# First attention of a two-layer block: three score banks used as a ring, and the outputs turned in a bank of the maxima

## The chip, the cores and the metric

One core of one Trainium2 chip runs the whole program. The metric is the device time of one execution in microseconds (us). Engines: TensorE (PE; its weight loads are listed apart as PEld), VectorE (DVE), ScalarE (ACT), GpSimd (POOL) and SyncE (SP), each with its own in-order queue; they wait for each other on semaphores. PSUM, where TensorE writes, has eight banks of 128 x 512 fp32 here: `banks[0]` to `banks[3]`, and `pair_banks[0]` and `[1]` of two banks each.

## What is computed

A two-layer block over x of shape (2, 1024, 128): attention, a mixture of experts, a second attention of another kind, a dense feed-forward, each on a layer-normed x and added to it. The change touches the first attention only, 16 heads of size 8 that share one key and one value head:

```python
def _L0_attn_ref(x, Wq, Wk, Wv):
    q = (x @ Wq.T).reshape(B, S, NH, DK).transpose(0, 2, 1, 3)
    k = x @ Wk.T
    v = x @ Wv.T
    dist = jnp.einsum('bhqd,bkd->bhqk', q, k) * scale
    dist = jax.nn.softmax(dist, axis=-1)
    att = jnp.einsum('bhqk,bkd->bhqd', dist, v)
```

## The kernel before

The first attention is cut into 16 units: 4 chunks of 512 queries times 4 groups of 4 heads. Each engine's program is a list written out by hand; nothing reorders it.

A softmax needs the maximum over all 1024 keys before the exponential, so the work is done twice. **Maxima**: for one head and 128 queries two matmuls write 128 x 1024 scores into one pair of banks (`maximum`, L482), and DVE reduces them to one column (`reduce`, L783). There are 16 such items in a unit, and they run ahead: during unit u the items of unit u + 1 from its ninth on and the first eight of unit u + 2 are made (`EARLY = 8`). The two pairs alternate, so item n waits for the reduction of item n - 2. GpSimd splits the negated maxima into three bf16 numbers (`parts`), TensorE turns them (`negated`, L537), ACT copies them (L677), and SP writes them by DMA as rows into the query operand, so that the second matmul yields score minus maximum at once. **Scores**: for each of 8 key tiles `kt` and 4 heads `h` one matmul (`scores`, L496) writes 128 keys x 512 queries, ACT takes the exponential (L670), and `values` (L505) multiplies by the values, in halves of 256 query columns and in column tiles, into `banks[2]`.

One key tile step on TensorE is: score 0, half a maximum, score 1, half a maximum, values of the step before (first half), score 2, half a maximum, score 3, half a maximum, values (second half). A key tile step thus feeds four exponentials and two reductions. I call a score, half maximum, score, half maximum, values half a **half step**; a unit has 16.

At the unit's end `result` (ACT, L683) copies `banks[2]` after the exponentials of kt 0 of the next unit, `outputs` (L548) turns the copy back with 4 transposes, and `add_result` (DVE, L791 to L797) divides and adds to x. `MIDDLE` puts one further piece of work into each of the units 0 to 7 (a query, key or value projection or the turning of a normed chunk); units 0 and 1 also hold statistics and normalising of a chunk on DVE.

Before the change scores use two banks, and everything else shares `banks[3]`:

```python
def score_bank(u, h):
    if u == UNITS - 1 and h >= 2:
        return pair_banks[h - 2][:, 1, :]
    return banks[h % 2][:, :]
...
elif not (u == 0 and kt == 0 and h < 2):
    pe.wait_ge(s_exp, u * EXPS + HG * kt + h - 1)
```

So a score waits for the exponential two before it; only the last unit, where no maxima are left, has four banks (L496 with output pair).

Of the kernel before, what the change touches and what calls it, by code (L numbers as in the profile page):

```python
# [22 lines left out]
P = 128  # L23
# [349 lines left out]
def first_attention(nc, ctx, sb, sem, b, norms, norm_banks, banks, pair_banks, split_ops, router_products, w_up,  # L373
# [36 lines left out]
    s_ot, s_recip, s_ratio, s_added = sem("s_ot"), sem("s_recip"), sem("s_ratio"), sem("s_added")  # L410
    neg_bank = banks[3][:, :].bitcast(BF16)
# [15 lines left out]

    def item(n):
# [11 lines left out]

    def score_bank(u, h):

        if u == UNITS - 1 and h >= 2:
            return pair_banks[h - 2][:, 1, :]
        return banks[h % 2][:, :]


    def tensor(pe):
# [21 lines left out]
        def maximum(n, half):  # L470

            u, t, h = item(n)
            if half == 0:
                if u == 0:
                    pe.wait_ge(s_first, h % SLOTS + 1)
                else:
                    pe.wait_ge(s_copied[u // GROUPS], COPIES)
                pe.wait_ge(s_k, CHUNKS if u >= UNITS // 2 else 2)
                if n >= 2:
                    pe.wait_ge(s_red, n - 1)  # L480
            first_key = (u // (UNITS // 2)) * SEQ + half * CH
            mm = nc.tensor.matmul(pair_banks[n % 2][:, half, :], query_rows(u, h, MROW)[:, P * t:P * (t + 1)],  # L482
                                  k_op[row_tile(h, MROW), first_key:first_key + CH], start=True, stop=True)
            if half:
                mm.then_inc(s_mx, 1)

        def scores(u, kt, h):

            if u == UNITS - 1 and (kt or h >= 2):

                if kt:
                    pe.wait_ge(s_exp, u * EXPS + HG * (kt - 1) + h + 1)
            elif not (u == 0 and kt == 0 and h < 2):
                pe.wait_ge(s_exp, u * EXPS + HG * kt + h - 1)
            key = (u // (UNITS // 2)) * SEQ + P * kt
            nc.tensor.matmul(score_bank(u, h), k_op[row_tile(h, KROWS), key:key + P], query_rows(u, h, KROWS),  # L496
                             start=True, stop=True).then_inc(s_sc, 1)
# [24 lines left out]
        def perform(task):  # L522
            name, n = task
            if name == "query":
                project_q(n, banks[3])
            elif name == "turn":
                norm.tensor(pe, n, [banks[3], banks[3]])
            elif name == "key":
                project_k(n, banks[3])
            else:  # L530
                project_v(n, banks[3])

        def negated(u):

            pe.wait_ge(s_nparts, u + 1)
            for t in range(TPC):
                mm = nc.tensor.transpose(neg_bank[0:MARKS * HG, P * t:P * (t + 1)],  # L537
                                         neg_parts[:, t, :, :, :].rearrange("p r n s -> p (r n s)"), ident16[:])
            mm.then_inc(s_nt, 1)

        def outputs(u):

            pe.wait_ge(s_pvcopy, u + 1)
            pe.wait_ge(s_ncopied, min(u + 2, UNITS))
            if u == UNITS - 1:
                pe.wait_ge(s_ratio, u)
            for t in range(TPC):
                mm = nc.tensor.transpose(banks[3][:, P * t:P * (t + 1)], pv_sb[:, P * t:P * (t + 1)], ident[:])  # L548
            mm.then_inc(s_ot, 1)

        def unit(u):

            last = u == UNITS - 1
            if last:
                pe.wait_ge(s_red, UNITS * MAXES)

            def part_of_maximum(kt, n):
                n, half = MAXES * (u + 1) + EARLY + 2 * kt + n // 2, n % 2
                if n < UNITS * MAXES:
                    maximum(n, half)  # L560

            def part_of_values(kt, half):
                if kt:
                    if kt == 1 and u and half == 0:
                        pe.wait_ge(s_pvcopy, u)
                    values(u, kt - 1, half)
                elif u:
                    values(u - 1, KT - 1, half)

            for kt in range(KT):  # L570
                if kt == 0:
                    pe.wait_ge(s_ndma, NDMA * (u + 1))
                scores(u, kt, 0)
# [41 lines left out]
        negated(0)  # L615
# [4 lines left out]
        pe.wait_ge(s_qrest, 1)  # L620
        for u in range(UNITS):
            unit(u)
# [5 lines left out]
    def scalar(act):  # L628
# [36 lines left out]
        def exponentials(u, kt):  # L665
            for h in range(HG):
                act.wait_ge(s_sc, u * EXPS + HG * kt + h + 1)
                if h == 0 and not (u == 0 and kt < 2):
                    act.wait_ge(s_pv, u * KT + kt - 1)
                nc.scalar.activation(probs[:, 2 * (kt % 2) + h // 2, h % 2, :], score_bank(u, h), ACT.Exp,  # L670
                                     scale=SCALE0 / COPIES0).then_inc(s_exp, 1)

        def negated(u):
            act.wait_ge(s_nt, u + 1)
            if u:
                act.wait_ge(s_ndma, NDMA * u)
            nc.scalar.activation(neg_t[:, :], neg_bank[0:MARKS * HG, 0:CH], ACT.Copy).then_inc(s_ncopied, 1)  # L677

        def result(u):
            act.wait_ge(s_pv, KT * (u + 1))  # L680
            if u:
                act.wait_ge(s_ot, u)
            nc.scalar.activation(pv_sb, banks[2][:, :], ACT.Copy).then_inc(s_pvcopy, 1)  # L683

        def perform(task):
            name, n = task
            if name == "query":
                high_q(n, banks[3])
            elif name == "turn":
                norm.scalar_copy(act, n, [banks[3], banks[3]])  # L690
            elif name == "key":
                high_k(n, banks[3])
            else:
                copy_v(n, banks[3])
# [8 lines left out]
        def unit(u):  # L703
            last = u == UNITS - 1
            for kt in range(KT):
                exponentials(u, kt)
# [4 lines left out]
                if kt == 4 and u in MIDDLE:  # L711
                    perform(MIDDLE[u])
                if kt == 6 and not last:
                    negated(u + 1)
                    if u in MIDDLE:
                        perform_second(MIDDLE[u])
# [28 lines left out]
        negated(0)  # L745
# [5 lines left out]
    def vector(dve):  # L751
# [28 lines left out]
        def reduce(n):  # L780
            u, t, h = item(n)
            dve.wait_ge(s_mx, n + 1)
            nc.vector.tensor_reduce(tops[:, u, t, h:h + 1], pair_banks[n % 2][:, :, :], axis=AX.XY,  # L783
                                    op=ALU.max).then_inc(s_red, 1)

        def add_result(u):

            c, g = divmod(u, GROUPS)
            bank = banks[3][:, :].rearrange("p (t h d) -> p t h d", t=TPC, h=HG)
            dve.wait_ge(s_ot, u + 1)  # L790
# [3 lines left out]
                                    recip[:, :, :].unsqueeze(3).to_broadcast([P, TPC, HG, DH0]), ALU.mult).then_inc(s_ratio, 1)  # L794
            dve.wait_ge(s_ratio, u + 1)
# [3 lines left out]
        def step(u):  # L799

            for k in range(MAXES):
# [6 lines left out]
                if k == 5 and u:  # L808
                    add_result(u - 1)
                if k == 7 and u in NORM_UNIT:  # L810
                    norm.normalise(dve, NORM_UNIT[u])
                if k == 10 and u in MIDDLE:
                    name, c = MIDDLE[u]
                    if name == "query":
                        rest_q(c, banks[3])
                    elif name == "key":
                        rest_k(c, banks[3])
# [34 lines left out]
    def gpsimd(pool):  # L852
# [5 lines left out]
        def parts(u):  # L858
# [4 lines left out]
            pool.wait_ge(s_red, MAXES * (u + 1))  # L863
# [820 lines left out]
```

## Time and profile before

| what | value |
|---|---|
| median of 3 runs | 957.7 us (956.85 to 957.71) |
| the profiled execution's own time | 953.49 us |
| its span, first to last instruction | 951.5 us |
| mean granted TensorE clock | 0.974 |
| PE, DVE, ACT busy over the span | 904.0, 651.4, 589.1 us |
| first attention | from the start to about 408 us |

The span is that of one profiled execution, which took 4.2 us less than the median of the timed runs. Busy time of PE is modelled: it fills waits between pipelined matmuls, so it doesn't say that TensorE is the limit of a stage. The part that the change touches ends near 408 us; what follows starts where it ends.

### The profile page before, as it was taken

What the parts mean: (1) busy time and instruction counts of PE and PEld (TensorE: products, weight loads), DVE (VectorE), ACT (ScalarE), POOL (GpSimd) and SP (SyncE); (2) the same over time, 40 slices, a digit from 0 to 9 for tenths busy, and PEclk for the clock granted to TensorE, in tenths of its full rate; (3) what the DMA queues carried; (4) which work ended last, traced back from release to release, by engine and by line L of the source; (5) the groups of instructions that cost most, each with busy time, mean ns of one, the idle gap of its engine ahead of it and who ended that gap; (6) DMA issues with size and microseconds to landing.
All of it is one profiled execution on the core that took longest, in us unless ns stands there. A gap on an engine that the chain in (4) does not pass through costs nothing.

```text
span 951.5 us, 16205 instructions
## 1 busy us (share of the span) xinstructions
PE 904.0 (95%) x6172; PEld 415.9 (44%) x6172; DVE 651.4 (68%) x1129; ACT 589.1 (62%) x1019; POOL 85.9 (9%) x141
## 2 busy tenths in 40 slices
PE   5799999999999999989999999999999999999997
PEld 2122322232322223268888883333333733333396
DVE  6999889988899997347566557655555375565533
ACT  3078888878888888942223336776766366676722
POOL 1000000000000001112323320000000000000000
PEclk8589999999999999989999999999999999999999
DMA  1301101000100100201111573420630125000001
GB/s 55 40 1 24 18 10 28 8 1 16 28 2 2 36 2 2 93 1 41 44 51 34 88 101 51 51 34 9 81 45 1 34 29 72 1 1 1 1 1 45
DMA packets 33435, 28.05 MB, mean 29 GB/s; under 512 B 3856, under 2 KB 32976, under 8 KB 33360
## 3 DMA queue, kind: packets, MB, share of 16 engines
q1 hardware_dynamic: 29400, 23.42, 13.8%
q10 hardware_dynamic: 3960, 3.61, 2.5%
q8 instruction: 50, 0.82, 0.4%
q14 instruction: 25, 0.20, 0.1%
HBM read 9.52 MB, written 1.05 MB: 11 GB/s over the span
## 4 chain that ended last, share of the span: by engine, by line
PE 50%; ACT 2%; DVE 2%; issue 1%; DMA 1%; ACTq 0%; DVEq 0%
PE bank L1283 14%; PE pair L1011 9%; PE pair L1265 7%; PE bank L1023 5%; PE bank L1235 4%; PE bank L1292 4%; PE bank L1331 3%; PE bank L204 2%; PE bank L1563 1%; PE pair L1549 1%; ACT probs L1361 1%; DMA first_arena<-parts 1%; ACT work L1376 0%; PE bank L310 0%; DVE work L1612 0%
## 5 line engine op out<-in xcount | busy, mean ns | idle before, releaser
L783 DVE TENSOR_REDUCE tops<-pair 128x1 f32<-128x1024 f32 x256 | 305.0, 1221 | 34.4 <-PE pair L482 28.1
L670 ACT ACTIVATE probs<-bank 128x512 f32<-128x512 f32 x496 | 268.6, 594 | 67.4 <-PE bank L496 63.5
L1361 ACT ACTIVATE probs<-pair 128x1024 f32<-128x1024 f32 x192 | 150.9, 811 | 73.6 <-PE pair L1265 73.2
L496 PE MATMUL bank<-first_arena,k_op 59*128 59x512 bf16 x464 | 160.6, 386 | 12.6 <-DMA first_arena<-neg_t 8.0
L482 PE MATMUL pair<-k_op,first_arena 56*128 56x512 bf16 x480 | 167.1, 394 | 3.6 <-DMA first_arena<-parts 1.5
L505 PE MATMUL bank<-probs,v_op 128*32 128x256 f32 x2048 | 165.1, 395 | 2.1 <-ACT probs L670 0.4
L1283 PE MATMUL bank<-probs,v_sb 128*64 128x512 f32 (+3 forms) x768 | 165.5, 511 | 0.0
L496 PEld LDWEIGHTS bank<-first_arena,k_op 59*128 59x128 bf16 x464 | 39.8, 93 | 143.2 <-ACT probs L670 113.5
L1449 DVE TENSOR_SCALAR probs<-probs 128x1024 f32<-128x1024 f32 (+3 forms) x160 | 84.7, 529 | 23.8 <-ACT probs L1361 23.0
L1011 PE MATMUL pair<-x_parts,w_parts 128*128 128x512 f32 x384 | 99.9, 409 | 1.1 <-DVE work L1090 1.1
L1055 ACT ACTIVATE work<-pair 128x512 f32<-128x512 f32 x64 | 37.8, 598 | 100.3 <-PE pair L1011 97.0
L1444 DVE SCALAR_TENSOR_TENSOR probs<-probs,tri 128x256 f32<-128x256 f32 x128 | 54.7, 427 | 62.7 <-ACT probs L1361 61.0
L1011 PEld LDWEIGHTS pair<-x_parts,w_parts 128*128 128x128 f32 x384 | 71.4, 192 | 17.1 <-issue 1.9
L1090 DVE TENSOR_TENSOR work<-work,pair 128x512 f32<-128x512 f32 x64 | 43.2, 686 | 50.9 <-ACT work L1055 50.8
L505 PEld LDWEIGHTS bank<-probs,v_op 128*32 128x32 f32 x2048 | 40.6, 108 | 78.2 <-issue 65.7
L1283 PEld LDWEIGHTS bank<-probs,v_sb 128*64 128x64 f32 x768 | 38.2, 134 | 61.1 <-issue 43.7
L1023 PEld LDWEIGHTS bank<-w_down,work 128*128 128x128 f32 x512 | 62.5, 193 | 4.2 <-issue 1.8
L1023 PE MATMUL bank<-w_down,work 128*128 128x128 f32 x512 | 62.7, 276 | 1.4 <-DVE x L1099 1.4
L1265 PE MATMUL pair<-first_arena 96*128 96x512 bf16 (+1 forms) x192 | 47.4, 329 | 0.3 <-ACT probs L1361 0.3
L1265 PE MATMUL pair<-second_arena 96*128 96x512 bf16 (+1 forms) x192 | 47.6, 329 | 0.0
L482 PEld LDWEIGHTS pair<-k_op,first_arena 56*128 56x128 bf16 x480 | 39.9, 93 | 12.1 <-issue 9.7
L1099 DVE SCALAR_TENSOR_TENSOR x<-bank,router_combine,x 128x128 f32<-128x128 f32 x128 | 35.9, 344 | 11.7 <-PE bank L1023 11.6
(141 smaller groups left out, 788.4 us busy)
## 6 DMA issues: line engine op xcount, KB each, us to landing
second_arena<-parts SPq DMA_DIRECT2D x48, 128.0 KB, 4.3
first_arena<-parts SPq DMA_DIRECT2D x49, 64.0 KB
first_arena<-parts ACTq DMA_DIRECT2D x24, 128.0 KB, 4.9
first_arena<-parts SPq DMA_DIRECT2D x24, 128.0 KB, 4.4
w_up<-gate_w SPq DMA_DIRECT2D x16, 128.0 KB, 2.5
w_up<-up_w SPq DMA_DIRECT2D x16, 128.0 KB, 2.5
w_down<-down_w SPq DMA_DIRECT2D x16, 128.0 KB, 2.6
x<-x_in SPq DMA_DIRECT2D x4, 256.0 KB, 3.2
```

The lines of the kernel that those rows point to most:

```text
L482: mm = nc.tensor.matmul(pair_banks[n % 2][:, half, :], query_rows(u, h, MROW)[:, P * t:P * (t + 1)], k_op[row_tile(h, MROW), first_key:fir ...
L496: nc.tensor.matmul(score_bank(u, h), k_op[row_tile(h, KROWS), key:key + P], query_rows(u, h, KROWS), start=True, stop=True).then_inc(s_sc, 1)
L505: mm = nc.tensor.matmul(banks[2][32 * h:32 * h + 32, cols], v_op[:, tile, :], probs[:, 2 * (kt % 2) + h // 2, h % 2, cols], start=(kt == 0 ...
L670: nc.scalar.activation(probs[:, 2 * (kt % 2) + h // 2, h % 2, :], score_bank(u, h), ACT.Exp, scale=SCALE0 / COPIES0).then_inc(s_exp, 1)
L783: nc.vector.tensor_reduce(tops[:, u, t, h:h + 1], pair_banks[n % 2][:, :, :], axis=AX.XY, op=ALU.max).then_inc(s_red, 1)
L1011: mm = nc.tensor.matmul(pair_banks[f][:, m, :], split.w[:, v % 2, wp, DFF0 * m + P * f:DFF0 * m + P * (f + 1)], split.x[:, xp, CH * c:CH * ...
L1023: mm = nc.tensor.matmul(banks[k % 2][:, P * t:P * (t + 1)], hidden[:, k % 2, f, P * t:P * (t + 1)], w_down[:, v % 2, f, :], start=(f == 0) ...
L1265: mm = nc.tensor.matmul(pair_banks[i % 2][:, h, q0:CH], op[:, 1, head, P * kt:P * (kt + 1)], op[:, 0, head, CH * c + q0:CH * (c + 1)], sta ...
L1283: mm = nc.tensor.matmul(banks[c][DV1 * h:DV1 * (h + 1), q0:CH], v_sb[:, kt, DV1 * h:DV1 * (h + 1)], probs[:, i % 4, h, q0:CH], start=(kt = ...
L1361: nc.scalar.activation(probs[:, i % 4, :, q0:CH], pair_banks[i % 2][:, :, q0:CH], ACT.Square, bias=1.0, scale=0.25).then_inc(s_square, 1)
L1444: mm = nc.vector.scalar_tensor_tensor(out=diagonal, in0=diagonal, scalar=1.0, in1=tri[:].unsqueeze(1).to_broadcast([P, 2, P]), op0=ALU.add ...
L1449: mm = nc.vector.tensor_scalar(tile[:, :, q0:CH], tile[:, :, q0:CH], 1.0, None, ALU.add)
```

## The change

- Scores take `banks[0]`, `banks[1]` and `banks[3]` in turn, a ring of three. The list `ring` is worked out when the program is built; besides the scores it holds the unit's projection or turning (`"task"`) and the turned negated maxima (`"negated"`) as elements with a turn of their own. Each element waits for the reader of the element three turns back (`wait_for_bank`). The last unit uses the ring as well, not the four banks.
- The transposes of `outputs` go to the second half of the pair of banks whose turn it is among the maxima, and take a turn of their own there; `turn_of_maximum` counts past them. The last unit's go to `banks[2]`. The semaphores `s_ot` and `s_ratio` are gone; `s_mx` and `s_red` count these too.
- Places: the projection's matmul stays ahead of kt 4, its first ACT read moves from behind the exponentials of kt 4 to ahead of them, its DVE read from behind the unit's item 10 to behind item 7, and its second ACT read to behind kt 5. `outputs` moves from behind kt 1 to behind kt 2. The negated maxima's ACT copy, and with it the DMA of the rows, moves from behind the exponentials of kt 6 to ahead of them. Normalising moves from item 7 to item 9.
- The values stay in halves of 256 columns, as they were; no matmul, exponential or reduction is added or removed.

```diff
+    TASK_AT, NEG_AT, OUTPUT_AFTER = 4, 6, 5
+    score_banks = (banks[0], banks[1], banks[3])
+    ring = []
+    for u in range(UNITS):
+        for kt in range(KT):
+            if kt == TASK_AT and u in MIDDLE:
+                ring.append(("task", u))
+            if kt == NEG_AT and u + 1 < UNITS:
+                ring.append(("negated", u + 1))
+            ring += [("score", EXPS * u + HG * kt + h) for h in range(HG)]
+    turn_of = {entry: e for e, entry in enumerate(ring)}
...
+    def turn_of_maximum(n):
+        u, k = divmod(n - MAXES - EARLY, MAXES)
+        return n + max(0, u - 1) + (1 if u >= 1 and k > OUTPUT_AFTER else 0)
...
+        def wait_for_bank(kind, n):
+            turn = turn_of[kind, n] - len(score_banks)
+            if turn < 0:
+                return
+            reader, m = ring[turn]
+            if reader == "score":
+                pe.wait_ge(s_exp, m + 1)
+            elif reader == "negated":
+                pe.wait_ge(s_ncopied, m + 1)
+            else:
+                consumed(MIDDLE[m])
...
         def outputs(u):
+            turn = turn_of_output(u)
             pe.wait_ge(s_pvcopy, u + 1)
-            pe.wait_ge(s_ncopied, min(u + 2, UNITS))
-            if u == UNITS - 1:
-                pe.wait_ge(s_ratio, u)
+            pe.wait_ge(s_red, turn - 1)
...
-                if kt == 1 and u:
+                if 2 * kt + 1 == OUTPUT_AFTER and u:
                     outputs(u - 1)
-                if kt == 3 and u in MIDDLE:
-                    if u:
-                        pe.wait_ge(s_ratio, u)
-                    perform(MIDDLE[u])
-                if kt == 5 and not last:
-                    if u in MIDDLE:
-                        consumed(MIDDLE[u])
-                    elif u:
-                        pe.wait_ge(s_ratio, u)
-                    negated(u + 1)
...
-                if k == 10 and u in MIDDLE:
+                if k == 2 * TASK_AT - 1 and u in MIDDLE:
```

TensorE in unit 9, around the transposes of the outputs (`ident,work`). Before, behind kt 1 into bank3, with the scores in bank0 and bank1:

```order
L505 MATMUL bank2<-probs,v_op 32x256 x4
L496 MATMUL bank0<-first_arena,k_op 128x512
L482 MATMUL pair1<-k_op,first_arena 128x512
L496 MATMUL bank1<-first_arena,k_op 128x512
L482 MATMUL pair1<-k_op,first_arena 128x512
L505 MATMUL bank2<-probs,v_op 32x256 x4
L548 MATMUL bank3<-ident,work 128x128 x4
L496 MATMUL bank0<-first_arena,k_op 128x512
L482 MATMUL pair0<-k_op,first_arena 128x512
```

Now, two half steps later, into a pair of the maxima, with the scores in three banks:

```order
L540 MATMUL bank2<-probs,v_op 32x256 x4
L531 MATMUL bank0<-first_arena,k_op 128x512
L508 MATMUL pair1<-k_op,first_arena 128x512
L531 MATMUL bank1<-first_arena,k_op 128x512
L508 MATMUL pair1<-k_op,first_arena 128x512
L540 MATMUL bank2<-probs,v_op 32x256 x4
L584 MATMUL pair0<-ident,work 128x128 x4
L531 MATMUL bank3<-first_arena,k_op 128x512
L508 MATMUL pair1<-k_op,first_arena 128x512
```

The transposes now stand between two items of the maxima in their rotation, and the maxima behind them use pair1, not pair0.

ACT in unit 8, around the copy of the negated maxima (`neg_t`). Before it is the last reader ahead of kt 7:

```order
L670 ACTIVATE probs<-bank0 128x512
L670 ACTIVATE probs<-bank1 128x512
L677 ACTIVATE neg_t<-bank3 12x512
L670 ACTIVATE probs<-bank0 128x512
L670 ACTIVATE probs<-bank1 128x512
```

Now it stands four exponentials earlier:

```order
L701 ACTIVATE probs<-bank0 128x512
L701 ACTIVATE probs<-bank1 128x512
L708 ACTIVATE neg_t<-bank3 12x512
L701 ACTIVATE probs<-bank0 128x512
L701 ACTIVATE probs<-bank1 128x512
L701 ACTIVATE probs<-bank3 128x512
```

The copy moved ahead of the exponentials of kt 6.

DVE in unit 3, from the division of unit 2's result (`recip`) to the rest of the query projection (`work<-bank3,parts`). Before, five reductions apart:

```order
L791 RECIPROCAL recip<-bank3 128x16
L793 TENSOR_TENSOR work<-bank3,recip 128x16x8
L797 TENSOR_TENSOR x<-x,work 128x4x32
L783 TENSOR_REDUCE tops<-pair0 128x1
L783 TENSOR_REDUCE tops<-pair1 128x1
L783 TENSOR_REDUCE tops<-pair0 128x1
L783 TENSOR_REDUCE tops<-pair1 128x1
L783 TENSOR_REDUCE tops<-pair0 128x1
L778 TENSOR_TENSOR work<-bank3,parts 128x512
```

Now two apart, and read from the ring's bank1:

```order
L825 RECIPROCAL recip<-pair0 128x16
L827 TENSOR_TENSOR work<-pair0,recip 128x16x8
L831 TENSOR_TENSOR x<-x,work 128x4x32
L816 TENSOR_REDUCE tops<-pair1 128x1
L816 TENSOR_REDUCE tops<-pair0 128x1
L810 TENSOR_TENSOR work<-bank1,parts 128x512
L816 TENSOR_REDUCE tops<-pair1 128x1
```

The read of the projection moved three reductions forward.

## Rows read from the trace of the kernel before

**Rows 1.** Waits from 50 to 400 us: who for whom, total us, times, longest

```profile
PEld bank L496 <- ACT probs L670: 121.7, 315, 1.0
...
ACT probs L670 <- PE bank L496: 56.0, 93, 2.1
DVE tops L783 <- PE pair L482: 25.3, 62, 1.1
...
PE bank L496 <- DMA first_arena<-neg_t: 8.0, 14, 0.8
```

**Rows 2.** Timeline of ACT: the result copies (start us, us, what)

```profile
75.24 0.60 ACT L683 ACTIVATE work<-bank 128x512 f32<-128x512 f32 x1
...
188.76 0.60 ACT L683 ACTIVATE work<-bank 128x512 f32<-128x512 f32 x1
213.37 0.60 ACT L683 ACTIVATE work<-bank 128x512 f32<-128x512 f32 x1
236.13 0.60 ACT L683 ACTIVATE work<-bank 128x512 f32<-128x512 f32 x1
...
366.49 0.60 ACT L683 ACTIVATE work<-bank 128x512 f32<-128x512 f32 x1
387.89 0.60 ACT L683 ACTIVATE work<-bank 128x512 f32<-128x512 f32 x1
...
407.45 0.60 ACT L683 ACTIVATE work<-bank 128x512 f32<-128x512 f32 x1 [1.19 <-PE bank L505]
```

**Rows 3.** Busy us of each engine in unit 8, then the granted clock

```profile
231.00:253.00 22.00, 21.08 (x208) 6.38 (x200) 19.99 (x21) 18.92 (x37) 2.10 (x5) 1.00 0.17 25
```

**Rows 4.** Timeline of DVE in unit 8, brackets are idle time before

```profile
239.91 2.57 DVE L783 TENSOR_REDUCE tops<-pair 128x1 f32<-128x1024 f32 x2 [0.47 <-PE pair L482]
242.40 0.25 DVE L791 RECIPROCAL recip<-bank 128x16 f32<-128x16 f32 x1
...
243.22 10.62 DVE L783 TENSOR_REDUCE tops<-pair 128x1 f32<-128x1024 f32 x9
```

**Rows 5.** Timeline of TensorE and ACT in unit 14, without maxima

```profile
376.96 0.60 PE L496 MATMUL bank<-first_arena,k_op 59*128 59x512 bf16 x2
...
377.38 2.19 ACT L670 ACTIVATE probs<-bank 128x512 f32<-128x512 f32 x4 [0.26 <-PE bank L496]
```

**Rows 6.** Timeline of TensorE in unit 15, four score banks

```profile
400.24 0.64 PE L505 MATMUL bank<-probs,v_op 128*32 128x256 f32 x8
400.81 0.60 PE L496 MATMUL bank<-first_arena,k_op 59*128 59x512 bf16 x2
...
401.91 0.60 PE L496 MATMUL pair<-first_arena,k_op 59*128 59x512 bf16 x2
```

**Rows 7.** Timeline of TensorE: outputs, negated maxima, a key projection

```profile
238.65 0.66 PE L548 MATMUL bank<-ident,work 128*128 128x128 f32 x4
...
379.29 0.39 PE L537 MATMUL bank<-ident,neg_parts 128*12 128x128 bf16 x4
...
150.94 1.12 PE L452 MATMUL bank<-xnT,wk_sb 128*128 128x512 f32 x2
```

**Rows 8.** Timeline of DVE: statistics of a chunk, and a query rest

```profile
52.29 0.86 DVE L85 BATCH_NORM_STATS2 bn<-x 128x6 f32<-128x128 f32 x4
...
53.48 2.33 DVE L783 TENSOR_REDUCE tops<-pair 128x1 f32<-128x1024 f32 x2
...
133.52 0.68 DVE L778 TENSOR_TENSOR work<-bank,parts 128x512 f32<-128x512 f32 x1
```

**Rows 9.** Value projection in unit 6 and TensorE behind it

```profile
196.78 1.95 PE L467 MATMUL bank<-wv_sb,xnT 128*128 128x8 f32 x16
...
199.20 1.08 PE L505 MATMUL bank<-probs,v_op 128*32 128x256 f32 x8
...
201.18 1.08 PE L505 MATMUL bank<-probs,v_op 128*32 128x256 f32 x8
```

**Rows 10.** Busy us of each engine behind that projection, then the granted clock

```profile
199.00:203.00 4.00, 4.00 (x32) 0.76 (x32) 2.45 (x2) 2.49 (x6) 0.47 (x2) 0.57 0.01 4
```

More of the change, by code:

```diff
@@ L485, in maximum @@
                 mm.then_inc(s_mx, 1)
-        def scores(u, kt, h):
[L489 to L494, printed above, removed]
+        def wait_for_bank(kind, n):
[9 more added lines that the diff above has]
+                consumed(MIDDLE[m])
+        def scores(u, kt, h):
+            n = EXPS * u + HG * kt + h
+            wait_for_bank("score", n)
             key = (u // (UNITS // 2)) * SEQ + P * kt
-            nc.tensor.matmul(score_bank(u, h), k_op[row_tile(h, KROWS), key:key + P], query_rows(u, h, KROWS),
+            nc.tensor.matmul(ring_bank("score", n)[:, :], k_op[row_tile(h, KROWS), key:key + P], query_rows(u, h, KROWS),
                              start=True, stop=True).then_inc(s_sc, 1)
@@ L572, in unit @@
                     pe.wait_ge(s_ndma, NDMA * (u + 1))
+                if kt == TASK_AT and u in MIDDLE:
+                    perform(u)
+                if kt == NEG_AT and not last:
+                    wait_for_bank("negated", u + 1)
+                    negated(u + 1, ring_bank("negated", u + 1))
                 scores(u, kt, 0)
@@ L614, in tensor @@
         pe.wait_ge(s_frest, SLOTS)
-        negated(0)
+        negated(0, banks[3])
         for n in range(MAXES + 2, MAXES + EARLY):
@@ L669, in exponentials, with negated @@
                     act.wait_ge(s_pv, u * KT + kt - 1)
-                nc.scalar.activation(probs[:, 2 * (kt % 2) + h // 2, h % 2, :], score_bank(u, h), ACT.Exp,
+                bank = ring_bank("score", EXPS * u + HG * kt + h)
+                nc.scalar.activation(probs[:, 2 * (kt % 2) + h // 2, h % 2, :], bank[:, :], ACT.Exp,
                                      scale=SCALE0 / COPIES0).then_inc(s_exp, 1)
-        def negated(u):
+        def negated(u, bank):
             act.wait_ge(s_nt, u + 1)
@@ L705, in unit @@
             for kt in range(KT):
+                if kt == TASK_AT and u in MIDDLE:
+                    perform(u)
+                if kt == NEG_AT and not last:
+                    negated(u + 1, ring_bank("negated", u + 1))
                 exponentials(u, kt)
@@ L710, in unit @@
                     norm.scalar_rstd(act, NORM_UNIT[u])
[L711 to L716, printed above, removed]
+                if kt == 5 and u in MIDDLE:
+                    perform_second(MIDDLE[u])
                 if last and kt in NORM_RSTDS:
@@ L744, in scalar @@
                           q_parts[ROWS * r:ROWS * (r + 1), 0, PRODUCTS0[n][0], :]).then_inc(s_copied[0], 16)
-        negated(0)
+        negated(0, banks[3])
         for u in range(UNITS):
@@ L788, in add_result @@
             c, g = divmod(u, GROUPS)
-            bank = banks[3][:, :].rearrange("p (t h d) -> p t h d", t=TPC, h=HG)
-            dve.wait_ge(s_ot, u + 1)
+            turn = turn_of_output(u)
+            bank = output_bank(u).rearrange("p (t h d) -> p t h d", t=TPC, h=HG)
+            dve.wait_ge(s_mx, turn + 1)
             nc.vector.reciprocal(recip[:, :, :], bank[:, :, :, DH0]).then_inc(s_recip, 1)
@@ L807, in step @@
                     norm.statistics(dve, NORM_UNIT[u])
[L808 removed]
+                if k == OUTPUT_AFTER and u:
                     add_result(u - 1)
[L810 to L812 removed]
+                if k == 2 * TASK_AT - 1 and u in MIDDLE:
                     name, c = MIDDLE[u]
                     if name == "query":
[L815 removed]
+                        rest_q(c, ring_bank("task", u))
                     elif name == "key":
[L817 removed]
+                        rest_k(c, ring_bank("task", u))
+                if k == 9 and u in NORM_UNIT:
+                    norm.normalise(dve, NORM_UNIT[u])
                 if k == 14 and u in MIDDLE and MIDDLE[u][0] == "key":
```

74 lines of the change are left out of this document (40 added, 34 removed).

## The prediction

> **What bounds the kernel now.** I read the page first: TensorE is busy nearly the whole span by the table ahead, but its busy time fills waits, so I went to the stage. The waits from 50 to 400 us [rows 1] show a loop: the weight load of a score waits 315 times for an exponential (121.7 us in total), the exponentials wait 93 times for a score (56.0 us), and the reductions 62 times for a maximum (25.3 us). So in turn each of the three engines waits for another, and none is full. The result copies mark the units [rows 2]: from 236.13 to 366.49 us six units without further work take 130.36 us, 21.73 each. In such a unit DVE is busy 19.99 of 22 us, ACT 18.92, and the granted clock is 1.00, the 2.4 GHz level [rows 3].
>
> Next, the pace that each engine could hold alone.
> - DVE: nine reductions in a row take 10.62 us [rows 4], 1.18 from start to start. `add_result` takes 243.22 - 242.40 = 0.82 us [rows 4]. A unit with 16 reductions: 18.9 + 0.8 = 19.7 us.
> - ACT: four exponentials take 2.19 us [rows 5], so 17.5 for 32, and with the copies of result and negated maxima, at an exponential's 0.55 each, 18.6.
> - TensorE: in the last unit, with four banks, the first scores of two half steps start 401.91 - 400.81 = 1.10 us apart [rows 6]. Sixteen make 17.6; outputs 0.66 and negated maxima about 0.35 [rows 7] bring 18.6.
>
> With two banks the loop is slower than any of them: in unit 14, where no maxima are left, ACT still idles 0.26 us before each four exponentials [rows 5], so a key tile takes 2.45 us, against 2.36 for two reductions, 2.20 for two half steps and 2.19 for ACT. DVE falls behind at a unit's start and end, and the loop at 2.45 cannot give it work faster: the 0.47 us before a reduction in unit 8 [rows 4] are a sample, and the rest of its idle time stands at the unit's two ends. So a unit costs 21.7, where DVE needs 19.7.
>
> **The change, part by part.**
>
> *Ring of three.* A score waits for the exponential three before it. Suppose the fourth exponential of a key tile ends at time 0. Scores 0 and 1 of the next tile are already in their banks, so ACT goes on for 1.10 us. TensorE does the values from 0 (0.57 until the next score starts, 400.24 to 400.81, [rows 6]), then score 2 at 0.57; ACT starts on it 377.38 - 376.96 = 0.42 later [rows 5], at 0.99, before ACT wants it at 1.05. The loop then runs at 2.20 us, below DVE's 2.36. So DVE becomes the limit, with 0.16 us a key tile for TensorE to catch up in.
>
> *Rows earlier.* The copy of negated maxima and the DMA behind it move ahead of four exponentials, 2.2 us. TensorE waits 8.0 us in 14 units for that DMA at a unit's start [rows 1], longest 0.8, so this wait goes in full. What is late next is the maxima themselves: the copy needs GpSimd's split behind item 7's reduction, which ends in kt 4, two key tiles ahead; I cost it at nothing. The transposes stand where they stood. SP's queue issues the same DMAs, those of the rows sooner.
>
> *Outputs in the rotation of the maxima.* The transposes wait for item 4's reduction, and with 0.66 us they end while item 5 (1.18) is reduced. The next maximum waits for item 5's reduction, and takes about 0.86 us until readable (0.42 behind the start of its second half, as for a score, and before that the first half, between 0.2 and 0.44 by the first); `add_result` covers 0.82 of it. The item after that waits for the division, 0.6 into `add_result`. Cost: nothing to 0.3. If that cover fails, DVE waits for the transposes, 0.66 per unit.
>
> *Tasks in the ring.* TensorE does the projection (1.12, [rows 7]) ahead of kt 4, ACT reads it at once (about 0.6, as L683 of the same form), and DVE reads it behind item 7. In DVE's time item 7 ends 1.2 us after the projection begins, the ACT read ends at 1.9: DVE idles 0.7, which it did not do at item 10, and behind it queue all later reductions, and score 2 of kt 4 as well, which waits for that read. A query unit then needs 19.7 + 0.68 [rows 8] + 0.7 = 21.1; a key unit has two DVE pieces, for which I take 0.7 each by the nearest row (0.68): 21.8. I add 0.3 for starts, as in every unit.
>
> *Value projection, unit 6.* 1.95 us of small matmuls [rows 9]; behind it the granted clock is 0.57 from 199 to 203 us [rows 10], mostly the 1.2 GHz level, and half steps are 201.18 - 199.20 = 1.98 us apart [rows 9]. TensorE's extra work delays item 8 by about 1.4, and two or three slow half steps cost (1.98 - 1.18) each, some 2.0. Between no delay and the 24.61 of now I take 19.7 + 1.4 + 2.0 + 0.3 = 23.4.
>
> *Last unit.* Three banks for four. It took 407.45 - 387.89 = 19.56 us [rows 2], and by the loop above three banks hold ACT's pace. ACT does its norm work between. Bounds: 0, and +2.1 if the loop ran at 2.45 for 8 tiles. I take 0, near the ring's own reckoning.
>
> **The sum** (intervals between result copies, [rows 2]):
> - Units 8 to 13: 130.36 to 6 x 20.0 (19.7 + 0.3) = 120.0: -10.4.
> - Unit 14: 21.40. Eight reductions and `add_result` are 10.3, four key tiles 8.8, negated maxima and starts 0.6: 19.7, so -1.7.
> - Unit 15: 0.
> - Units 1 to 5: 188.76 - 75.24 = 113.52. Units 1 and 2: 2 x 19.7, statistics 53.48 - 52.29 = 1.19 [rows 8], normalising at the same price, starts and a turning 0.7: 42.5. Units 3 to 5 (query, key, key): 21.4 + 22.1 + 22.1 = 65.6. Together 108.1: -5.4.
> - Unit 6: 24.61 to 23.4: -1.2.
> - Unit 7 (query): 22.76 to 21.4: -1.4.
> - Unit 0 has both DVE pieces of norm and a query; its loop begins when the clock is low. I give it the -1.0 of a late start and one avoided wait, by choice.
>
> Together -21.1 us: the profiled execution 953.49 to 932.4, its span 951.5 to 930.4, and the median of the runs, which is 4.2 above it, 957.7 to 936.6. What follows the first attention is the same program and starts that much earlier.
>
> **Rivals.**
> - *DVE never idles.* Then units 8 to 13 take 19.7 (-12.2), unit 14 -2.0, units 1 to 5 -9.1 (98.5 + 2.4 + 0.7 + 2.8 = 104.4), unit 6 -4.9, unit 7 -2.4, unit 0 -2.0 by choice: -32.6, 925.1 us. For it: nine reductions without a gap now [rows 4]. Against it: the projection's read behind item 7, and the value projection. What lies between it and mine (under 929): 0.10.
> - *Half the gain: the rotations bind each other.* TensorE is in order: a maximum that waits for DVE holds the next score, and a score that waits for ACT holds the next half maximum. In unit 8 both happen. If each unit keeps 1 us more of idle DVE (the 0.66 of the outputs and a wait like the 0.47 of [rows 4]) in 15 units, the gain is 21.1 - 15 = 6: 952. Between, 943 to 955: 0.20.
> - *It doesn't do what it says.* The limit moves from ACT's banks to the two pairs, each wait for an exponential turns into one for a reduction of the same length, and only the wait for the DMA goes: 8.0 us at most, partly covered; 956 to 957.7. For it: 121.7 us of waits for exponentials could be of DVE's making. Against it: unit 14 pays them without maxima. 0.04.
> - *Slower: the clock.* After the value projection the clock fell, and TensorE now pauses at every projection and output for DVE. A fall of 4 us costs two slow half steps, 2 x (1.98 - 1.18) = 1.6 us. The gain of 21.1 is gone at 13 falls; one in each of 15 units costs 24: 960.6. The Trainium skill ("TensorE: Matmul & The Clock Gate", A second HAM failure mode: psum-queue depth-cycling) tells of a kernel whose matmuls walk through PSUM banks and pause briefly between groups, and whose clock swings between its levels; this is the case here by its form, more so with more banks. By that rule the time would be above; by the row it stays out, since the clock is 1.00 through 22 us of just such waits [rows 3]. 0.06.
>
> **Numbers.** Forecast (929 to 943): 0.60. Above: 0.10, 0.20, 0.04, 0.06. The range 927 to 950 leaves out half of the first rival (0.05), the second above 950 (0.05) and the last two (0.10). A measurement tells about 0.2%, 1.9 us. Faster 0.90, within 0.2% 0.04, slower 0.06.
>
> **What would show it.** In the profile after: result copies 20.0 us apart in units 8 to 13; ACT no longer idle before each four exponentials in unit 14, its key tiles at 2.2; reductions 1.18 apart with next to no idle in plain units; no wait of a score for the rows' DMA; DVE idle about 0.7 ahead of each projection's read; the clock as before in unit 8. I am wrong if DVE idles over 1 us in a plain unit (the rotations bind), if unit 15 takes over 20.5 (three banks are too few), or if the clock is below 1.00 outside units 0 and 6.

## The result and the profile after

The changed kernel takes 922.56 us (median of 4 runs, 922.10 to 922.82) against 957.28 us before (4 runs, 951.0 to 957.71): a ratio of 0.9661, interval 0.9629 to 0.9692. The profiled execution of the changed kernel took 922.10 us, its span is 920.1 us. I had forecast 936.6 us, from 927 to 950: the direction and the place were as forecast, the size was too small, and the time lies below the range.

First the result copies of the changed kernel on ACT, which mark the units as [rows 2] did (start us, us, what):

```profile
73.63 0.60 ACT L714 ACTIVATE work<-bank 128x512 f32<-128x512 f32 x1
...
179.98 0.60 ACT L714 ACTIVATE work<-bank 128x512 f32<-128x512 f32 x1 [0.20 <-PE bank L540]
201.22 0.60 ACT L714 ACTIVATE work<-bank 128x512 f32<-128x512 f32 x1
222.43 0.60 ACT L714 ACTIVATE work<-bank 128x512 f32<-128x512 f32 x1
241.76 0.60 ACT L714 ACTIVATE work<-bank 128x512 f32<-128x512 f32 x1
...
338.40 0.60 ACT L714 ACTIVATE work<-bank 128x512 f32<-128x512 f32 x1
357.70 0.60 ACT L714 ACTIVATE work<-bank 128x512 f32<-128x512 f32 x1
377.60 0.60 ACT L714 ACTIVATE work<-bank 128x512 f32<-128x512 f32 x1 [1.19 <-PE bank L540]
```

Set against [rows 2] they give the whole difference of the two spans, term by term:

| stretch | before | after | change | forecast |
|---|---|---|---|---|
| start to the first copy (unit 0) | 75.24 | 73.63 | -1.6 | -1.0 |
| units 1 to 5 | 113.52 | 106.35 | -7.2 | -5.4 |
| unit 6 (value projection) | 24.61 | 21.24 | -3.4 | -1.2 |
| unit 7 | 22.76 | 21.21 | -1.6 | -1.4 |
| units 8 to 13 | 130.36 | 115.97 | -14.4 | -10.4 |
| unit 14 | 21.40 | 19.30 | -2.1 | -1.7 |
| unit 15 | 19.56 | 19.90 | +0.3 | 0 |
| all that follows | 544.05 | 542.50 | -1.6 | 0 |
| span | 951.5 | 920.1 | -31.4 | -21.1 |

A plain unit takes 19.33 us, not 20.0. The busy times of the stretch that holds most of unit 8, to be read beside [rows 3] (us; busy of PE, PEld, DVE, ACT, POOL with their counts; granted clock):

```profile
225.00:245.00 20.00, 19.65 (x212) 5.44 (x208) 19.76 (x21) 18.67 (x36) 0.95 (x4) 1.00 0.16 26
```

DVE was idle 2 us in 22, now 0.24 in 20. The clock is at 1.00, as before. The waits of the stage, 50 to 370 us (who for whom: total us, times, longest):

```profile
PEld bank L531 <- ACT probs L701: 79.8, 207, 0.8
PEld bank L540 <- ACT probs L701: 70.8, 168, 0.8
...
ACT probs L701 <- PE bank L531: 19.0, 40, 1.3
...
PE bank L540 <- ACT work L714: 4.6, 15, 0.3
DVE tops L816 <- PE pair L508: 4.1, 10, 1.8
```

Beside [rows 1]: ACT waits 19.0 us for scores, not 56.0; DVE waits 4.1 for maxima, not 25.3; no score waits for the rows' DMA. The waits of PEld are those of weight loads that stand ready early, and they alone say little: the matmuls of TensorE go on. Their timeline around the outputs in unit 8 shows what is left:

```profile
226.10 0.38 PE L531 MATMUL bank<-first_arena,k_op 59*128 59x512 bf16 x1
226.10 0.38 PE L508 MATMUL pair<-k_op,first_arena 56*128 56x512 bf16 x1
226.41 0.64 PE L540 MATMUL bank<-probs,v_op 128*32 128x256 f32 x8
226.98 0.66 PE L584 MATMUL pair<-ident,work 128*128 128x128 f32 x4
227.56 0.39 PE L531 MATMUL bank<-first_arena,k_op 59*128 59x512 bf16 x1
227.96 0.37 PE L508 MATMUL pair<-k_op,first_arena 56*128 56x512 bf16 x1
...
237.04 0.39 PE L531 MATMUL bank<-first_arena,k_op 59*128 59x512 bf16 x1
...
238.15 0.39 PE L531 MATMUL bank<-first_arena,k_op 59*128 59x512 bf16 x1
...
242.41 0.64 PE L540 MATMUL bank<-probs,v_op 128*32 128x256 f32 x8 [0.34 <-ACT work L714]
```

Half steps start 238.15 - 237.04 = 1.11 us apart; the transposes take 227.56 - 226.98 = 0.58; the half maximum behind them waits 0.40, from 227.56 to 227.96, for the reduction of item 5; the values of kt 1 wait 0.34 for the result copy. With 0.32 for the negated maxima: 16 x 1.108 + 0.58 + 0.32 + 0.40 + 0.34 = 19.4, against 19.33. So TensorE's matmuls and these two waits fill the unit now, and DVE stands right behind it. A half maximum adds nothing to a half step here: it starts with its score, both at 226.10.

### The profile page after: what moved, and what is told of

It is laid out like the page before. It is cut to its first block, busy times and chain, and to the rows that moved or that the text cites. A ratio compares the mean times of both kernels' runs of the same rounds, so it can differ in the third digit from the quotient of the medians.

```text
span 920.1 us, 16207 instructions
## 1 busy us (share of the span) xinstructions
PE 879.8 (96%) x6172; PEld 402.0 (44%) x6172; DVE 643.0 (70%) x1129; ACT 589.5 (64%) x1019; POOL 85.8 (9%) x141
## 3 DMA queue, kind: packets, MB, share of 16 engines
HBM read 9.52 MB, written 1.05 MB: 11 GB/s over the span
## 4 chain that ended last, share of the span: by engine, by line
PE 52%; ACT 2%; DVE 2%; issue 1%; DMA 1%; ACTq 0%; DVEq 0%
PE bank L1317 15%; PE pair L1045 9%; PE pair L1299 8%; PE bank L1057 6%; PE bank L1269 4%; PE bank L1326 4%; PE bank L1365 3%; PE bank L204 2%; PE bank L1597 1%; PE pair L1583 1%; ACT probs L1395 1%; DMA first_arena<-parts 1%; ACT work L1410 0%; DVE work L1646 0%; PE bank L310 0%
## 5 line engine op out<-in xcount | busy, mean ns | idle before, releaser
L816 DVE TENSOR_REDUCE tops<-pair 128x1 f32<-128x1024 f32 x256 | 295.7, 1219 | 8.9 <-PE pair L508 6.9
L701 ACT ACTIVATE probs<-bank 128x512 f32<-128x512 f32 x512 | 275.5, 595 | 30.8 <-PE bank L531 26.3
L508 PE MATMUL pair<-k_op,first_arena 56*128 56x512 bf16 x480 | 149.0, 391 | 4.6 <-DVE tops L816 4.0
L531 PE MATMUL bank<-first_arena,k_op 59*128 59x512 bf16 x480 | 149.0, 382 | 1.7 <-DVE work L788 0.9
L531 PEld LDWEIGHTS bank<-first_arena,k_op 59*128 59x128 bf16 x480 | 31.3, 93 | 97.1 <-ACT probs L701 75.3
L1269 PE MATMUL bank<-wv_sb,xnT 128*128 128x128 f32 x256 | 36.9, 287 | 5.4 <-DVE work L217 3.6
```

The lines of the kernel that those rows point to most:

```text
L508: mm = nc.tensor.matmul(pair_banks[turn_of_maximum(n) % 2][:, half, :], query_rows(u, h, MROW)[:, P * t:P * (t + 1)], k_op[row_tile(h, MRO ...
L531: nc.tensor.matmul(ring_bank("score", n)[:, :], k_op[row_tile(h, KROWS), key:key + P], query_rows(u, h, KROWS), start=True, stop=True).the ...
L816: nc.vector.tensor_reduce(tops[:, u, t, h:h + 1], pair_banks[turn % 2][:, :, :], axis=AX.XY, op=ALU.max).then_inc(s_red, 1)
L1269: mm = nc.tensor.matmul(banks[2][:, P * k:P * (k + 1)], xnT[:, col:col + P], wv_sb[:, pair:pair + P], start=True, stop=True)
```

## The experiments

The comparisons are with the kernel before, run on the same chip; its medians there were 956.4, 956.7 and 956.6 us. Run to run it moves between 951 and 958 us, the changed kernel between 922 and 925, so about 3 us is what a single median tells.

**Two banks in the ring.** All places and the outputs' rotation stay as changed.

```diff
-    score_banks = (banks[0], banks[1], banks[3])
+    score_banks = (banks[0], banks[1])
```

> The changed kernel with a ring of two score banks (banks 0 and 1), all places and the rotation of the outputs as changed. Theory: the third bank is what lifts the limit. With two banks a key tile of scores and exponentials cannot go under the 2.45 us seen in unit 14 before, so a unit is at least 8 x 2.45 = 19.6 plus outputs 0.6 and negated maxima 0.3 plus the wait for the result copy 0.3 = 20.8 against 19.33 now: 1.5 us in 15 units, and the projections, which now hold one of two banks, cost more: 945 to 957 us. Rival: the gain comes from the earlier DMA of the rows and from the new places, the third bank adds little: 922 to 932 us.

Measured 958.59 us, ratio to before 1.0037 (1.0017 to 1.0056), just above the 945 to 957 expected: without the third bank the whole gain is gone. Its ACT in a plain unit:

```profile
244.59 2.24 ACT L701 ACTIVATE probs<-bank 128x512 f32<-128x512 f32 x4 [0.22 <-PE bank L531]
247.63 1.09 ACT L701 ACTIVATE probs<-bank 128x512 f32<-128x512 f32 x2 [0.80 <-PE bank L531]
...
251.53 2.19 ACT L701 ACTIVATE probs<-bank 128x512 f32<-128x512 f32 x4 [0.26 <-PE bank L531]
```

The 0.26 us before every four exponentials is back, as in [rows 5]. Plain units take 21.25 us, 0.5 less than before: from 240 to 368 us no score waits for the rows' DMA, where before five of six plain units held such a wait, 3.8 us in all. Units 3 to 7 take about 24, against 22.8 to 24.6 before, as each projection now holds one of the two score banks. Another 3.4 us lie behind the first attention, where TensorE's clock was low for longer (0.50 from 423 to 431 us); the same program there takes 547.5 us from the last result copy on, against 544.05 in the profile before. The Trainium skill ("Trainium Kernel Development and Optimization", Best Practices) reads bubbles that recur evenly as a sign that SBUF or PSUM may have run out; these runs bear it out, for one more bank removes the 0.26 us and one bank less brings it back.

**Rows late.** The turned negated maxima and their copy one key tile later, so the copy is again the last thing ahead of kt 7's exponentials.

```diff
-    TASK_AT, NEG_AT, OUTPUT_AFTER = 4, 6, 5
+    TASK_AT, NEG_AT, OUTPUT_AFTER = 4, 7, 5
```

> The changed kernel with the negated maxima turned and copied one key tile later (ahead of kt 7), so the DMA of the rows starts about where it did before the change. Theory: the wait for this DMA at a unit's start comes back, 0.6 to 0.9 us in 14 units: 930 to 935 us. Rival: the three banks let TensorE run on and the wait is covered by the slack: 921 to 925 us.

Measured 939.79 us, ratio 0.9857 (0.9830 to 0.9884): 17 us above the changed kernel, more than either expectation. Its TensorE at the start of a unit:

```profile
249.06 0.39 PE L531 MATMUL bank<-first_arena,k_op 59*128 59x512 bf16 x1 [1.16 <-DMA first_arena<-neg_t]
```

The copy ended at 246.28 (start 245.69, 0.59 long), so copy to score is 2.8 us, as before the change, where a score started at 186.17 behind a copy that ended at 183.40. This delay is the same in both, but with three banks the exponentials and scores that used to cover it run faster, and the longest wait grows from 0.8 us to 1.2. Plain units take 20.57 us, 1.24 more than with the rows early, and 14 times that is the 17 us. With the result of the ring of two this makes a square, though not a clean one, since the kernel before also differs in the places of outputs and projections: two banks, rows late 957; two banks, rows early 959; three banks, rows late 940; three banks, rows early 922.6. With two banks earlier rows are worth 0.5 us a plain unit, which the total does not show because units 3 to 7 and the clock behind them took it back; with three banks they are worth 1.24 us a unit, 17 us in all.

**Outputs behind kt 1**, where they were.

```diff
-    TASK_AT, NEG_AT, OUTPUT_AFTER = 4, 6, 5
+    TASK_AT, NEG_AT, OUTPUT_AFTER = 4, 6, 3
```

> The changed kernel with the transposes of the outputs and their division two items earlier (behind kt 1, item 3), as before the change. Theory: place alone is worth little; but the transposes then stand in the same key tile as the wait for the result copy (0.34 us), and both delay the maxima together, so DVE may idle a little: 0 to +0.3 us a unit, 922 to 927 us. Rival: the later place is a real part of the gain: 930 us or more.

Measured 924.34 us (922.07 to 924.40), ratio 0.9682 (0.9659 to 0.9705); plain units 19.28 us. The place is worth nothing that can be told.

**Half of each reduction**, in the changed kernel. The maxima are over half of the keys only.

```diff
-            nc.vector.tensor_reduce(tops[:, u, t, h:h + 1], pair_banks[turn % 2][:, :, :], axis=AX.XY,
+            nc.vector.tensor_reduce(tops[:, u, t, h:h + 1], pair_banks[turn % 2][:, :, 0:CH // 2], axis=AX.XY,
```

> The changed kernel with the reductions reading only half of the columns (the maxima are then over half of the keys). It takes about 0.53 us off each of 256 reductions. Theory: in the changed kernel TensorE's own row of work sets the unit (16 half steps of 1.108, outputs 0.58, negated maxima 0.32, waits 0.34 for the result copy and 0.41 for a reduction at the outputs, together 19.35 against 19.33 measured); only the 0.41 goes: 6 us plus some 5 at the start of the stage, where 24 reductions run with nothing else (TensorE slow there), 909 to 915 us. Rival, DVE is the limit as I forecast: units fall to the next limit, ACT or TensorE at 18.6, so 11 us plus those 5: 904 to 908 us.

Measured 909.90 us, ratio 0.9537 (0.9514 to 0.9560). Plain units take 18.94 us: TensorE's sum without its wait of 0.40 for the reduction at the outputs is 19.0. The first copy comes 4.7 us earlier, at 68.90.

**The same edit in the kernel before.**

> The kernel before, with the reductions reading only half of the columns (the maxima are then over half of the keys). Theory: the loop of two banks sets the unit before, 8 x 2.45 plus outputs 0.6, negated maxima 0.3, a wait for the rows' DMA of about 1, so a plain unit falls from 21.73 only to about 21.3, 6 us in all, plus the 5 at the start of the stage that the changed kernel showed too: 944 to 949 us. Rival, DVE takes its part in the loop before: plain units fall to 20.6 or less, 935 us or below.

Measured 946.01 us, ratio 0.9913 (0.9884 to 0.9942). Plain units take 21.5 us, 0.2 less than with whole reductions; 4.3 us of the gain stand ahead of the first copy (70.99). DVE had next to no part in the old pace: the loop between TensorE and ACT over two banks set it.

**Half of the value matmuls**, in the changed kernel: 128 of every 256 query columns, so half of the outputs is not computed.

```diff
-            cols = slice(HALF_CH * half, HALF_CH * (half + 1))
+            cols = slice(HALF_CH * half, HALF_CH * half + HALF_CH // 2)
```

> The changed kernel with the value matmuls over 128 of every 256 query columns (half of the outputs is then not computed). This takes about 0.2 us off each half step on TensorE and nothing off the others. Theory: TensorE sets the unit at 19.33, and right behind it stands DVE with 16 x 1.135 + 0.86 = 19.0, so units fall to 19.0 to 19.1: 917 to 920 us, if the clock stays. Rival, TensorE alone is the limit and DVE has room: units fall to ACT's 18.6, 911 us or below. Second rival, DVE is already the limit at 19.33: no change, 922 us.

Measured 924.69 us (one of four runs at 915.81), ratio 0.9655 (0.9605 to 0.9704), and the time misleads here: TensorE's clock was low in the last unit (granted 0.50 from 360 to 380 us), which took 25.69 us instead of 19.90, and in unit 1 (0.50 from 80 to 84 us). Why it fell is not shown. The units without a fall tell: plain ones take 18.96 us, so neither rival holds. Its DVE in a plain unit:

```profile
226.62 0.29 DVE L831 TENSOR_TENSOR x<-x,work 128x128 f32<-128x128 f32 x1
226.87 18.19 DVE L816 TENSOR_REDUCE tops<-pair 128x1 f32<-128x1024 f32 x16
244.98 0.24 DVE L825 RECIPROCAL recip<-pair 128x16 f32<-128x16 f32 x1
```

Sixteen reductions from 226.87 to the reciprocal at 244.98 are 1.132 us each, and the unit is full of DVE work. With the 0.86 us of `add_result`, whose reciprocal before the sixteen starts at 226.01, DVE's own pace is 16 x 1.132 + 0.86 = 18.97, not the 19.7 of my forecast.

**Both halvings.**

> The changed kernel with both halvings: reductions over half of the columns and value matmuls over half of theirs (outputs incomplete). Theory: with DVE (19.0) and TensorE (18.9 by the kernel with half reductions) both out of the way, the unit comes down to ACT, 32 exponentials of 0.548 and two copies: 18.6. So plain units at 18.5 to 18.7, where each halving alone gave 18.95. The time depends on the clock, which fell in places when TensorE had less work: 905 to 915 us. Rival: the coupling of the banks, not an engine, sets 18.95, and it stays there.

Measured 880.41 us, ratio 0.9216 (0.9190 to 0.9241): far below my expectation. Plain units take 16.95 us, and ACT shows what I had wrong. Twelve exponentials in this kernel, and ten in the changed one:

```profile
225.87 5.88 ACT L701 ACTIVATE probs<-bank 128x512 f32<-128x512 f32 x12
```

```profile
229.48 5.51 ACT L701 ACTIVATE probs<-bank 128x512 f32<-128x512 f32 x10 [0.40 <-PE bank L531]
234.90 0.59 ACT L708 ACTIVATE neg_t<-bank 12x512 bf16<-12x512 bf16 x1
```

From 225.87 to the next copy at 231.59 they are 0.477 us apart, in the changed kernel (234.90 - 229.48) / 10 = 0.542. ACT alone needs 32 x 0.477 + 2 x 0.48 = 16.2 us for a unit, 3 us under the unit of the changed kernel. In this kernel it is the fullest engine (busy 19.65 of 20 us from 225 to 245), and the 0.7 us between 16.2 and 16.95 I did not take apart. The clock stayed at 1.00 in the last unit here (316 to 336 us), which took 18.60 us, although the same half of the value matmuls is left out as above: less work for TensorE does not by itself bring the clock down.

**The projection read one item later** on DVE (behind item 8), in the changed kernel.

```diff
-                if k == 2 * TASK_AT - 1 and u in MIDDLE:
+                if k == 2 * TASK_AT and u in MIDDLE:
```

> The changed kernel with DVE's read of the projection one item later (behind item 8, not 7). Theory: DVE waits about 1 us for ACT's first read of the projection in the four query and two key units (5.2 us in all in the trace after); with one more reduction ahead of it the wait goes, but the score that needs that bank comes 1.1 us later: between -3 and +3 us, 920 to 925. Rival: TensorE's wait for the bank grows by more than DVE saves, 926 or more.

Measured 930.50 us, ratio 0.9748 (0.9717 to 0.9780), the rival's case: the units with a query or key task take 22.3 to 22.7 us, not 21.2 to 21.8, since the score that needs the bank waits a reduction longer. The scores' waits for DVE's read of a projection, 1.8 us in all five together in the changed kernel, are 7.0 here. Those units make 4.0 us together; another 1.5 us of the profiled execution is a fallen clock in unit 6.

**Two tries to beat the changed kernel**, by taking away the wait of 0.34 us for the result copy. One moves the value matmuls of kt 1 behind the third score:

```diff
                 part_of_maximum(kt, 1)
-                part_of_values(kt, 0)
+                late = kt == 1 and u > 0
+                if not late:
+                    part_of_values(kt, 0)
                 scores(u, kt, 2)
                 part_of_maximum(kt, 2)
+                if late:
+                    part_of_values(kt, 0)
                 scores(u, kt, 3)
```

> The changed kernel; in kt 1 of each unit the first half of the values, which waits 0.34 us for the copy of the result, moves behind score 2 and its half maximum. Theory: score 2 (0.22 us) covers most of that wait and TensorE gains up to 0.3 us a unit, of which DVE (19.0) lets nearly all through: 918 to 921 us. Rival: the score two places later now waits instead, or DVE takes the gain back: 922 to 924 us.

Measured 927.84 us, ratio 0.9720 (0.9691 to 0.9749); plain units 19.53, so both expectations missed. TensorE shows where the 0.2 us went:

```profile
225.99 0.39 PE L531 MATMUL bank<-first_arena,k_op 59*128 59x512 bf16 x1
...
226.56 0.37 PE L508 MATMUL pair<-k_op,first_arena 56*128 56x512 bf16 x1 [0.19 <-DVE tops L820]
```

The score now runs ahead, but the half maximum beside it has to wait for a reduction and starts 0.57 us behind its score; the values behind it start 1.05 us after the result copy (226.87 - 225.82), where in the changed kernel they start 0.65 after it (242.41 - 241.76). DVE's pace takes the gain back, and more. The other makes both value halves in the first half step of kt 0 and lets ACT copy the result behind the second exponential:

```diff
                 part_of_values(kt, 0)
+                if kt == 0:
+                    part_of_values(kt, 1)
...
-                part_of_values(kt, 1)
+                if kt:
+                    part_of_values(kt, 1)
...
             for h in range(HG):
+                if kt == 0 and u and h == 2:
+                    result(u - 1)
                 act.wait_ge(s_sc, u * EXPS + HG * kt + h + 1)
...
                 exponentials(u, kt)
-                if kt == 0 and u:
-                    result(u - 1)
```

> The changed kernel; in kt 0 both value halves of the unit before stand in the first half step, and ACT copies the result behind the second exponential instead of the fourth, so that the value matmul of kt 1 no longer waits 0.34 us for the copy. Theory: TensorE's wait goes, but score 2 of kt 0 comes 0.57 us later and ACT, with 0.7 us of room in a unit, waits for it: units between 19.1 and 19.4, 919 to 924 us. Rival: what ACT loses comes back as a wait of the next values: above 924.

Measured 931.44 us, ratio 0.9732 (0.9703 to 0.9761); plain units 19.56. The waits for the result copy (2.0 us in six plain units of the changed kernel, 222 to 338 us) are gone, but now scores wait 1.8 us and values 1.1 us for exponentials in six such units (224 to 341 us), which the changed kernel doesn't do there. That accounts for most of the 0.2 us. The two profiled executions, 931.5 us each, also hold a part that lies outside the units: behind the first attention, where the program is the same, they take 547.4 us against 542.5, with the clock at 0.50 from 390 to 402 us. No version here beats the changed kernel.

**The changed kernel again**, beside the last ones.

> The changed kernel once more, as the reference for the two beside it on this chip, and to see whether its clock falls behind the value projection. Theory: 922 to 923 us where it doesn't fall, 2 us more in a run where it does (in the kernel with the outputs behind kt 1 three of four runs lay 2.3 us above the fourth).

Measured 924.63 us (922.22 to 925.02), ratio 0.9673 (0.9646 to 0.9700). Plain units take 19.33 us as before; unit 6 takes 204.07 - 181.30 = 22.8 where it took 21.24. Its busy times behind the value projection, and those of the first profile of the changed kernel in the same place (granted clock third from the end):

```profile
192.00:194.00 2.00, 2.00 (x16) 0.33 (x12) 1.24 (x2) 1.10 (x4) 0.00 (x0) 0.50 0.03 8
```

```profile
191.00:195.00 4.00, 4.00 (x48) 1.33 (x48) 3.95 (x5) 3.94 (x9) 0.00 (x0) 1.00 0.02 4
```

The fall of the clock behind the value projection belongs to an execution, not to a kernel: it is there in the profile before [rows 10], absent in the first profile after, there again in the second.

## Why the forecast was right in direction and too small in size

- **The loop of two banks was the limit before.** Held. The ring of two brings the old time back, and halved reductions in the kernel before take 0.2 us off a plain unit.
- **With three banks the loop no longer limits.** Held: in the second half of unit 14 twelve exponentials follow each other with no wait listed, 6.47 / 3 = 2.16 us a key tile, and the unit takes 19.3 us.

```profile
351.35 6.47 ACT L701 ACTIVATE probs<-bank 128x512 f32<-128x512 f32 x12
```

- **DVE becomes the limit at 19.7 us and each unit keeps 0.3 of starts.** This step failed. Units 8 to 13 gave 14.4 us, not 10.4, and the 4.0 between them are this step's. I took the pace of DVE from the nine reductions in 10.62 us [rows 4], which the trace merges into one row. Taken one by one the starts differ. Reductions of the kernel before, each from a narrow window:

```profile
243.22 1.22 DVE L783 TENSOR_REDUCE tops<-pair 128x1 f32<-128x1024 f32 x1
...
244.35 1.22 DVE L783 TENSOR_REDUCE tops<-pair 128x1 f32<-128x1024 f32 x1
...
250.14 1.22 DVE L783 TENSOR_REDUCE tops<-pair 128x1 f32<-128x1024 f32 x1
...
251.48 1.23 DVE L783 TENSOR_REDUCE tops<-pair 128x1 f32<-128x1024 f32 x1
```

and of the changed kernel:

```profile
228.59 1.23 DVE L816 TENSOR_REDUCE tops<-pair 128x1 f32<-128x1024 f32 x1
229.73 2.35 DVE L816 TENSOR_REDUCE tops<-pair 128x1 f32<-128x1024 f32 x2
```

  251.48 - 250.14 = 1.34 is a reduction that waited, 229.73 - 228.59 = 1.14 one that did not, and 244.35 - 243.22 = 1.13 is the same in the kernel before: the pace could be read there. The row of nine held waits too short to be listed. Six units at 16 x (1.18 - 1.135) = 0.7 us are 4.3 us, with the 0.3 for starts 6.1. Of these TensorE's row of work, at 19.33 against DVE's 19.0, takes back some 2. So the limit I named stands second, 0.3 us behind TensorE, and its size was off by 0.7. My 18.6 us for TensorE had neither the wait of 0.34 for the result copy nor the 0.40 for a reduction at the outputs. That its half step came out right was partly luck: I read 1.10 us from a unit without maxima [rows 6], and it holds with them (1.108) because each half maximum starts together with its score. The same error sits in my pace for ACT, 0.548 for 0.477, but cost nothing.
- **Units 1 to 5 and 7** missed 2.0 us for the same reason. The wait of DVE for a projection's first read (0.7 forecast) is there and is longer, 0.97 us in unit 0 and 1.00 to 1.09 in units 3, 4, 5 and 7.
- **Unit 0** gave -1.6 us for the -1.0 that I had set by choice. The second profile of the changed kernel has the first copy at 74.98, 0.3 us before the old 75.24, so most of this term is how executions differ.
- **Unit 6** missed 2.2 us: I carried the fallen clock over (2.0 us), and it did not fall in that execution. In the second profile it fell, and cost 1.5.
- **Rows earlier.** Forecast to remove the wait in full, and it did. What I did not see is that the wait would have grown to as much as 1.2 us a unit without it: the step is worth 17 us, not the 8.0 of [rows 1], though the forecast's total did not depend on that.
- **Last unit.** +0.3 us with three banks for four, as bounded.
- **What follows, forecast 0, gave -1.6 us**: at the start of the experts the clock was low twice before (0.57 from 414 to 418 us, 0.69 from 422 to 426) and for less time after (1.00 from 384 to 388, 0.73 from 388 to 392, 0.85 from 392 to 396). This part of the program is unchanged, and over all the profiles here it takes from 542.5 to 547.5 us, so the -1.6 is chance as well.
- **The step from span to median.** I subtracted the sum from a median 4.2 us above the profiled execution. The changed kernel's median stands 0.5 above its own profiled one, so 3.7 us of the miss are in this step. The runs of the kernel before go from 951.0 to 957.8 us, and the longer ones have the lower mean clock (0.978 at 951.2, 0.969 at 957.8). So some of the 34.7 us between the medians is clock and not the change; the spans of the two profiles, 31.4 us apart, hold less of it. Where the clock fell in the longer runs no profile shows. With the 10.3 us of the span they make the 14.0 between 936.6 and 922.6.
- **The rivals.** "DVE never idles" at 925.1 was nearest, with the floor too high by the same pace. "The rotations bind each other" came only in small: DVE idles 0.24 us in 20, where over 1 was the sign; the wait of TensorE at the outputs is 0.40, which half reductions take away (19.33 to 18.94), and outputs at either place give the same time. Of the clock: at 1.00 in every stretch of 20 us from 60 to 380 us of the changed kernel's profile; the rule of the Trainium skill ("TensorE: Matmul & The Clock Gate", A second HAM failure mode: psum-queue depth-cycling) did not show in them. In the second profile it fell behind the small matmuls of the value projection.

## What to carry to other kernels

A row that merges back-to-back instructions can hide short waits between them. Before an engine's pace is taken as its floor, take the smallest distance between two starts, and see whether the same operation goes faster where nothing can hold it. When three engines hand banks round in a ring, one more bank gives its whole gain only if the next waits (here the rows' DMA) are moved in the same change: the third bank with the rows late gave half of the 35 us, the earlier rows with two banks 0.5 us a plain unit and nothing in the total, and both together the whole.

## What the runs showed of the hardware

- A 128x1024 fp32 reduction from PSUM lasts 1.22 us in its row, but the next starts 1.135 us after it; a 128x512 exponential lasts 0.595 and the next starts after 0.477.
- A DMA of the rows (12 x 512 bf16) from copy end to the score that reads them takes 2.8 us, with two banks (plain units of 21.7 us) and with three (20.6 us).
- The granted clock can decide the sign of a comparison: with half of the value matmuls left out it was 0.50 in the last unit, which took 25.69 us for 19.90, and the gain of 0.4 us a unit was lost there. With the reductions halved as well it was 1.00 in that unit. What brings the fall is not shown.
